# A graph and mixture-of-experts layer on one Trainium2 core: the last stage computes only each token's two experts

## The chip, the cores and the metric

The kernel runs on one core of one Trainium2 chip. The metric is the device time of one execution in microseconds (us). A core has TensorE (PE), VectorE (DVE), ScalarE (ACT), GpSimd (POOL) and SyncE (SP), and 16 DMA engines that all queues share.

## The reference, cut to what matters

N = 3125 nodes of D = 256 numbers, E = 50000 edges sorted by `dst`.

```python
xn = layernorm(x)
x = x + relu(segment_sum(edge_weight[:, None] * xn[dst], src, N) @ w_gnn) + linear_attention(xn)
z = layernorm(layernorm(x)) * gamma + beta          # 3125 tokens, 256 wide
top_vals, top_idx = top_k(z @ Wr + br, 2)           # 8 experts, 2 for each token
w = softmax(top_vals)
for e in range(8):
    h = gelu(z @ W1[e] + b1[e])                     # 256 -> 512
    y = y + (h @ W2[e] + b2[e]) * w_full[:, e]      # 512 -> 256, w_full is 0 for six of the eight
out = x + y
```

## The kernel before

**First part.** VectorE loads the edges (line 389), sorts each edge into one of NT = 25 tiles of T = 125 nodes, and gives it a slot: a tile has C = 17 blocks of 128 slots, 425 blocks in all. GpSimd writes the records of 19 x 17 = 323 edge columns into the DRAM tensor `slots` with one indirect DMA for each column (line 491). Beside it run two sweeps over the 25 tiles (normalisation, projections, attention), and at the end the other 68 columns are placed by one-hot matmuls on TensorE (line 797) and go to the DRAM tensor `placed`. The weights of all experts are split there into a high and a low fp32r half (`w1h`, `w1l`, `w2h`, `w2l`), which lie in SBUF for good.

**Last stage.** It begins with `stage2_done` (line 1131). Its tiles are taken in pairs, 12 pairs and one single tile. While pair p goes through the experts, pair p + 1 is summed:

- SP loads `slot_rec` and `slot_more` of a tile, DVE adds them (`records`), GpSimd gathers each of the 34 blocks of a pair with one indirect DMA (`gather`, line 516) into `rows`.
- ACT scales a block to its fp32r high half (`high_rows`, line 669), DVE makes the low half (`low_rows`, line 1162) and a one-hot matrix for up to six blocks (line 1156), and PE adds two matmuls a block (lines 825 and 826) into `agg`.
- `norms` gives x2 and z, `turn` transposes z, PE computes logits, DVE and ACT the gate values (`route`).
- For each of the 8 experts all 250 tokens of the pair are computed in split precision: 24 matmuls of 250 columns (`hidden`), gelu on ACT (line 679), halves `h_h` (line 685) and `h_l` (line 1244), 24 matmuls of 256 columns (`output`), and DVE adds the result times the gate (`add_y`, line 1258).

Each engine runs its own instruction stream in order; semaphores join them. The order of one pair on PE, ACT and DVE is written out by hand in `pair`.

## Time and profile before

| | |
|---|---|
| median of three runs | 1317.04 us (1315.56 to 1323.51) |
| span of the profiled execution, first to last instruction | 1310.7 us |
| median less that span | 6.3 us |
| busy: PE, weight loads, DVE, ACT, GpSimd | 985.6, 918.4, 877.2, 622.6, 778.7 us |
| mean granted TensorE clock | 0.916 of full speed |

The page gives busy time by engine, a strip of 40 slices, the DMA queues, the chain of work that ended last, groups by line, and DMA issues. The trace's own answers add timelines and busy time by stretch. A clock of 1.00 in them is TensorE at 2.4 GHz, 0.50 is 1.2 GHz. The profiled execution's own time is not given apart from its span.

### The profile page before, as it was taken

To read this page: it belongs to the slowest core of one execution; us is meant where nothing else is said; L and a number is where in the kernel's file an instruction comes from. 1 tells how busy PE (TensorE), PEld (TensorE's weight loads), DVE (VectorE), ACT (ScalarE), POOL (GpSimd) and SP (SyncE) were. 2 spreads that over 40 slices of the span, in tenths; PEclk is the share of its full clock that TensorE was granted. 3 is DMA by queue.
4 is the path that set the end of the run, shared out by engine and by line. 5 is a ranking of instruction groups with operands and counts; after the bars stand their busy time and mean duration, and the time that the engine had idled before them with its cause. 6 is when DMAs were issued, how large, how long until landed. Compare 5 with 4: busy or idle time off the path is not lost.

```text
span 1310.7 us, 25747 instructions
## 1 busy us (share of the span) xinstructions
PE 985.6 (75%) x7197; PEld 918.4 (70%) x7197; DVE 877.2 (67%) x2357; ACT 622.6 (48%) x1562; POOL 778.7 (59%) x757
## 2 busy tenths in 40 slices
PE   0002878876779000349999999999999999999998
PEld 0001666654578000239999999999999999999998
DVE  0997555556689000357778787877878788787652
ACT  0001343434379000236576566756657575665644
POOL 0057777777788777667565656556565555656000
PEclk9999999988789555559999999999999999999999
DMA  4200111136510010333333333233332323333000
GB/s 112 100 2 13 49 46 44 41 109 198 144 26 3 3 30 2 101 104 103 104 91 99 107 86 102 78 98 90 98 111 82 98 81 98 90 97 102 20 10 4
DMA packets 77953, 97.60 MB, mean 74 GB/s; under 512 B 33229, under 2 KB 61512, under 8 KB 77916
## 3 DMA queue, kind: packets, MB, share of 16 engines
q0 software_dynamic: 30736, 56.41, 15.8%
q10 hardware_dynamic: 26296, 23.20, 6.3%
q1 hardware_dynamic: 20884, 17.55, 4.4%
q8 instruction: 17, 0.28, 0.1%
q14 instruction: 20, 0.16, 0.0%
HBM read 81.24 MB, written 15.20 MB: 74 GB/s over the span
## 4 chain that ended last, share of the span: by engine, by line
PE 52%; POOL 26%; issue 10%; DVE 4%; DMA 3%; ACT 2%; SPq 1%; POOLq 1%; ACTq 0%; DVEq 0%
POOL slots L491 24%; PE yp L811 7%; PE yp L813 7%; PE yp L812 7%; PE hp L812 7%; PE hp L811 7%; PE hp L813 7%; PE agg L825 3%; PE agg L826 3%; POOL rows L516 2%; DVE seen L931 2%; ACT h L679 1%; DMA weight<-in_edge_weight 1%; PE misc L883 1%; SPq L391 1%
## 5 line engine op out<-in xcount | busy, mean ns | idle before, releaser
L516 POOL DMA_INDIRECT rows<-table,slot_col x425 | 430.3, 1013 | 261.6 <-issue 143.8
L491 POOL DMA_INDIRECT slots<-rec_buf x323 | 347.1, 1075 | 173.7 <-issue 173.4
L679 ACT ACTIVATE h<-hp,b_s 128x250 f32<-128x250 f32 (+1 forms) x416 | 167.3, 454 | 236.0 <-PE hp L813 236.0
L669 ACT ACTIVATE rows_h<-rows,slot_rec 128x256 fp32r<-128x256 f32 x425 | 180.4, 496 | 135.0 <-DMA rows<-table,slot_col 133.3
L813 PE MATMUL hp<-xf_h,w1l 128*128 128x250 f32 (+1 forms) x832 | 233.9, 281 | 0.0
L812 PE MATMUL hp<-xf_l,w1h 128*128 128x250 f32 (+1 forms) x832 | 233.4, 281 | 0.0
L811 PE MATMUL hp<-xf_h,w1h 128*128 128x250 f32 (+1 forms) x832 | 233.0, 280 | 0.0
L811 PE MATMUL yp<-w2h,h_h 128*125 128x256 f32 x800 | 226.6, 283 | 0.0
L812 PE MATMUL yp<-w2l,h_h 128*125 128x256 f32 x800 | 224.7, 281 | 0.0
L813 PE MATMUL yp<-w2h,h_l 128*125 128x256 f32 x800 | 224.7, 281 | 0.0
L825 PE MATMUL agg<-rows_h,onehot 128*125 128x256 f32 x425 | 119.5, 312 | 125.4 <-DVE rows L1162 125.3
L1244 DVE TENSOR_TENSOR h_l<-h,h_h 128x500 fp32r<-128x500 f32 (+1 forms) x208 | 134.1, 659 | 93.9 <-ACT h_h L685 88.5
L1162 DVE SCALAR_TENSOR_TENSOR rows<-rows,slot_rec,rows_h 128x256 fp32r<-128x256 f32 x425 | 176.9, 477 | 24.6 <-ACT rows_h L669 24.3
L825 PEld LDWEIGHTS agg<-rows_h,onehot 128*125 128x125 f32 x425 | 82.6, 194 | 137.0 <-issue 108.9
L812 PEld LDWEIGHTS hp<-xf_l,w1h 128*128 128x128 f32 x832 | 159.1, 191 | 0.0
L811 PEld LDWEIGHTS hp<-xf_h,w1h 128*128 128x128 f32 x832 | 158.8, 191 | 0.0
L813 PEld LDWEIGHTS hp<-xf_h,w1l 128*128 128x128 f32 x832 | 158.2, 190 | 0.0
L811 PEld LDWEIGHTS yp<-w2h,h_h 128*125 128x125 f32 x800 | 148.6, 186 | 4.3 <-issue 4.3
L812 PEld LDWEIGHTS yp<-w2l,h_h 128*125 128x125 f32 x800 | 148.6, 186 | 0.0
L813 PEld LDWEIGHTS yp<-w2h,h_l 128*125 128x125 f32 x800 | 148.6, 186 | 0.0
L685 ACT ACTIVATE h_h<-h 128x500 fp32r<-128x500 f32 (+1 forms) x208 | 126.1, 606 | 7.9
L826 PE MATMUL agg<-rows,onehot 128*125 128x256 f32 x425 | 111.1, 291 | 0.0
(177 smaller groups left out, 1521.5 us busy)
## 6 DMA issues: line engine op xcount, KB each, us to landing
stage<-in_L_ffn_W ACTq DMA_DIRECT2D x16, 512.0 KB, 5.2
rows<-table,slot_col POOLq DMA_INDIRECT x425, 2.8
x_in<-in_x ACTq DMA_DIRECT2D x50, 125.0 KB
slots<-rec_buf POOLq DMA_INDIRECT x323
extra<-zeros SPq DMA_DIRECT2D x4, 781.2 KB
table<-g_out ACTq DMA_DIRECT2D x25, 125.0 KB
mixed<-k_map ACTq DMA_DIRECT2D x25, 125.0 KB
mixed_in<-mixed SPq DMA_DIRECT2D x25, 125.0 KB
```

Of the source, the lines that this page charges most:

```text
L491: pool.indirect_dma_start(slots, bass.IndirectOffsetOnAxis(ap=rec_buf[:, b, c, 3:4].bitcast(I32), axis=0), rec_buf[:, b, c, :], None, boun ...
L516: pool.indirect_dma_start(rows[:, c, :].bitcast(F32), None, table, bass.IndirectOffsetOnAxis(ap=slot_col[:, b, c:c + 1], axis=0))\
L669: act.activation(rows_h[:, q % HIGH, :], rows[:, c, :].bitcast(F32), ACT.Copy, scale=slot_rec[:, b, c, 1:2]).then_inc(rows_high, 1)
L679: act.activation(h[:, c, 0:n], hp[:, e % 2, c, 0:n], ACT.Gelu, bias=b1_s[:, e, c:c + 1]).then_inc(h_set, 1)
L685: act.activation(h_h[:, e % 2, c - 1:c + 1, 0:n], h[:, c - 1:c + 1, 0:n], ACT.Copy).then_inc(h_high, 1)
L811: pe.matmul(o, lh, rh, start=start, stop=False)
L812: pe.matmul(o, lh, rl, start=False, stop=False)
L813: return pe.matmul(o, ll, rh, start=False, stop=stop)
L825: pe.matmul(agg[0:T, b, :], onehot[:, e % 2, i, :], rows_h[:, q % HIGH, :], start=c == 0, stop=False)
L826: pe.matmul(agg[0:T, b, :], onehot[:, e % 2, i, :], rows[:, c, :], start=False, stop=c == C - 1).then_inc(block_added, 1)
L1162: dve.scalar_tensor_tensor(rows[:, c, :], rows[:, c, :].bitcast(F32), slot_rec[:, b, c, 1:2], rows_h[:, (first + blocks.index((b, c))) % H ...
L1244: dve.tensor_tensor(h_l[:, e % 2, r, 0:n], h[:, r, 0:n], h_h[:, e % 2, r, 0:n].bitcast(F32), ALU.subtract).then_inc(h_split, 1)
```

## The change

**Experts.** All tokens no longer go through all experts. Every token's z is written twice, once for each of its two experts, to a DRAM tensor `routed`, which has a region of 26 x 128 rows for each expert; a row holds z, the gate value and the token's number (ROW = 258 words). The place in the region is a running rank, computed with small matmuls and DVE operations (`logits`, `rank`), 4 indirect DMAs from GpSimd a pair (`send`). Full blocks of 128 rows of one expert become slots, 56 in all; a table of slots is built after each pair (`start`, `table`). A slot is fetched by SP at an address read from the table, transposed, multiplied by one expert's weights (PE reads the expert's number into a register, before `hidden` and before `expert`: 1 + 6 matmuls of 512 columns, 1 + 12 of 256), and added to `out` in DRAM by an indirect DMA of GpSimd that accumulates (`give`). `out` gets x2 first. `full_slots(p)` says how many slots may be used after pair p: 0, 0, 4, 8, 12, 16, 20, 24, 28, 32, 36, 39 and, after the last one, 56. Before the last 17, the rest of each expert's last block is filled with rows of weight 0 (`fill`, nine DMAs from SP).

**Sums.** A block is added by one fp32 matmul; the one-hot matrix holds the edge weights (two DVE operations for up to six blocks, `hot`), and the high and low halves of the rows are gone. `rows` is a ring of 12.

**Order.** `stages()` gives each item a position in units of one block of the sum; every engine walks that one list, unrolled.

**Around it.** The placed sums stay in SBUF; the whole of `slots` is loaded once into `scattered` and added there once. The edges are loaded as 128 partitions of 390 and a last column of 80, instead of 127 partitions of 391 and a rest. b1 and b2 are loaded by rows and added by a matmul with a one-hot `pick` (`bias_rows`), in place of the element-wise load of b1.

```diff
+PAIRS = -(-NT // 2)
+PER_PAIR = 2 * C
+PART = 6
+RING = 12
+ROOM = 26 * P
+ROW = D + 2
+EMPTY_BLOCK = NE * ROOM // P
+SLOTS = (2 * N - NE) // P + NE
+BIAS = HID + D
+SPARE_TILES = 3
+XBUF = 6
+YBUF = 3
...
+def full_slots(p):
+    if p < 0:
+        return 0
+    if p == PAIRS - 1:
+        return SLOTS
+    return max(0, -(-(2 * 2 * T * (p + 1) - NE * (P - 1)) // P))
...
+    at, pos = [], 0
+    for p in range(PAIRS):
+        begin = p * PER_PAIR
+        for q in range(blocks_of(p)):
+            at.append((begin + q, 9, "sum", p, q))
+        for i in range(parts_of(p)):
+            at.append((begin + i * PART - 4, 0, "hot", p, i))
+        end = begin + blocks_of(p)
+        for d, name in ((0, "x2"), (1, "norm"), (6, "turn"), (8, "logits"), (12, "rank"), (14, "start"), (16, "table"), (19, "send"), (21, "landed")):
+            at.append((end + d, 1, name, p, 0))
+        lo, hi = full_slots(p - 1), full_slots(p)
+        pos = max(end + 27, pos)
+        for i, k in enumerate(range(lo, hi + 1)):
+            if k < hi:
+                if k == lo:
+                    at.append((pos - 1, 2, "turn_in", k, 0))
+                at.append((pos, 3, "hidden", k, 0))
+                if k + 1 < hi:
+                    at.append((pos + 2, 4, "turn_in", k + 1, 0))
+            if k > lo:
+                at.append((pos + 3, 5, "expert", k - 1, 0))
+                at.append((pos + 12, 6, "give", k - 1, 0))
+            if k < hi:
+                at.append((pos + 5, 7, "turn_hidden", k, 0))
+                at.append((pos - 5, 8, "fetch", k, 0))
+            pos += 6
...
-        rows = sb("rows", [P, C, D], F32R)
-        rows_h = sb("rows_h", [P, HIGH, D], F32R)
-        onehot = sb("onehot", [P, 2, PART, T], F32R)
-        slot_rec = sb("slot_rec", [P, 2, C, 4])
-        slot_more = sb("slot_more", [P, 2, C, 4])
-        slot_col = sb("slot_col", [P, 2, C], I32)
+        rows = sb("rows", [P, RING, D])
+        onehot = sb("onehot", [P, 2, PART, T])
...
-                sp.dma_start(t[0:P - 1, :], v[0:(P - 1) * J].rearrange("(p j) -> p j", p=P - 1)).then_inc(edges_in, 16)
-                sp.dma_start(t[P - 1:P, 0:LAST], v[(P - 1) * J:E].rearrange("(p j) -> p j", p=1)).then_inc(edges_in, 16)
+                sp.dma_start(t[:, 0:FULL], v[0:P * FULL].rearrange("(p j) -> p j", p=P)).then_inc(edges_in, 16)
+                with nc.allow_non_contiguous_dma(reason="the last 80 edges"):
+                    sp.dma_start(t[0:LAST, FULL:J], v[P * FULL:E].rearrange("(p j) -> p j", p=LAST)).then_inc(edges_in, 16)
...
+            sp.dma_start(scattered[:, :, :], slots_by_lane).then_inc(slots_in, 16)
+            sp.wait_ge(slots_set, 1)
...
+                if name == "table" and p == PAIRS - 1:
+                    sp.wait_ge(fill_set, 1)
+                    for e in range(NE):
+                        r = sp.value_load(end_at[0:1, e:e + 1], min_val=0, max_val=(NE - 1) * ROOM + N)
+                        sp.dma_start(routed[bass.ds(r, P), :], fill[:, e, :]).then_inc(fill_out, 16)
+                    sp.dma_start(routed[EMPTY_BLOCK * P:(EMPTY_BLOCK + 1) * P, :], fill[:, NE, :]).then_inc(fill_out, 16)
+                if name == "landed":
+                    sp.wait_ge(routed_set[p % 2], 16 * rows_sent(p))
+                if name == "fetch":
+                    k, u = p, update_of(p)
+                    sp.wait_ge(table_set, u + 1)
+                    if u == PAIRS - 1:
+                        sp.wait_ge(fill_out, 16 * (NE + 1))
+                    if k >= XBUF:
+                        sp.wait_ge(y_added, 16 * (k - XBUF + 1))
+                    r = sp.value_load(slot_at[0:1, k:k + 1], min_val=0, max_val=EMPTY_BLOCK * P)
+                    sp.dma_start(x_blk[:, k % XBUF, :], routed[bass.ds(r, P), :]).then_inc(x_blk_in[k % XBUF], 16)
...
+            for name, p, q in plan:
+                if name == "sum":
+                    x_ = p * PER_PAIR + q
+                    if x_ >= RING:
+                        pool.wait_ge(block_added, x_ - RING + 1)
+                    pool.indirect_dma_start(rows[:, x_ % RING, :], None, table,
+                                            bass.IndirectOffsetOnAxis(ap=slot_col[:, x_:x_ + 1], axis=0))\
+                        .then_inc(row_in[x_ % RING], 16)
+                if name == "send":
+                    pool.wait_ge(z_copied, p + 1)
+                    pool.wait_ge(to_row_set, p + 1)
+                    apart(pool, pool_passed)
+                    for b in range(tiles_of(p)):
+                        for k in range(2):
+                            pool.indirect_dma_start(routed, bass.IndirectOffsetOnAxis(ap=to_row[0:T, p % 2, b, k:k + 1], axis=0),
+                                                    z[0:T, p % 2, b, k, :], None).then_inc(routed_set[p % 2], 16)
+                if name == "give":
+                    k = p
+                    pool.wait_ge(y_set, k + 1)
+                    for b in range(2):
+                        pool.wait_ge(x2_stored[b], 16 * ((update_of(k) + 2 - b) // 2))
+                    if k:
+                        pool.wait_ge(y_added, 16 * k)
+                    apart(pool, pool_passed)
+                    pool.indirect_dma_start(out, bass.IndirectOffsetOnAxis(ap=x_blk[:, k % XBUF, D + 1:ROW].bitcast(I32), axis=0),
+                                            y[:, k % YBUF, :], None, bounds_check=N - 1, oob_is_err=True,
+                                            compute_op=ALU.add).then_inc(y_added, 16)
...
+                if name == "turn_in":
+                    act.wait_ge(x_turned, k + 1)
+                    if k >= 2:
+                        act.wait_ge(hidden_mm, k - 1)
+                    act.activation(x_h[:, k % 2, :, :], x_tp, ACT.Copy).then_inc(x_high, 1)
+                if name == "hidden":
+                    act.wait_ge(hidden_mm, k + 1)
+                    if k >= 2:
+                        act.wait_ge(h_turned, k - 1)
+                    act.activation(h[:, k % 2, :], h_p[k % 2], ACT.Gelu).then_inc(h_set, 1)
+                if name == "turn_hidden":
+                    act.wait_ge(h_turned, k + 1)
+                    if k >= 2:
+                        act.wait_ge(expert_mm, k - 1)
+                    act.activation(h_h[:, k % 2, :, :], h_tp, ACT.Copy).then_inc(h_high, 1)
+                if name == "expert":
+                    act.wait_ge(expert_mm, k + 1)
+                    if k >= YBUF:
+                        act.wait_ge(y_added, 16 * (k - YBUF + 1))
+                    act.activation(y[:, k % YBUF, :], y_p, ACT.Copy, scale=x_blk[:, k % XBUF, D:D + 1]).then_inc(y_set, 1)
...
+                if name == "sum":
+                    x_ = p * PER_PAIR + q
+                    b, c, part = q // C, q % C, q // PART
+                    if q == 0 and p:
+                        pe.wait_ge(agg_taken, 2 * p)
+                    if q % PART == 0:
+                        pe.wait_ge(onehot_set, p * parts_of(0) + part + 1)
+                    pe.wait_ge(row_in[x_ % RING], 16 * (x_ // RING + 1))
+                    pe.matmul(agg[0:T, b, :], onehot[:, (p * parts_of(0) + part) % 2, q % PART, :], rows[:, x_ % RING, :],
+                              start=c == 0, stop=c == C - 1).then_inc(block_added, 1)
...
+                if name == "turn_in":
+                    pe.wait_ge(x_blk_in[k % XBUF], 16 * (k // XBUF + 1))
+                    if k:
+                        pe.wait_ge(x_low, k)
+                    for c in range(KD):
+                        m = pe.transpose(x_tp[:, c, :], x_blk[:, k % XBUF, c * P:(c + 1) * P], ident[:, :])
+                    m.then_inc(x_turned, 1)
+                if name == "hidden":
+                    e = pe.value_load(slot_e[0:1, k:k + 1], min_val=0, max_val=NE - 1)
+                    pe.wait_ge(x_low, k + 1)
+                    if k >= 2:
+                        pe.wait_ge(h_set, k - 1)
+                    pe.matmul(h_p[k % 2], pick[:, k % 2, :], bias_rows[:, 0:HID], start=True, stop=False)
+                    for c in range(KD):
+                        high = w1h[:, bass.ds(e, 1), c, :].rearrange("p e n -> p (e n)")
+                        low = w1l[:, bass.ds(e, 1), c, :].rearrange("p e n -> p (e n)")
+                        pe.matmul(h_p[k % 2], x_h[:, k % 2, c, :], high, start=False, stop=False)
+                        pe.matmul(h_p[k % 2], x_h[:, k % 2, c, :], low, start=False, stop=False)
+                        m = pe.matmul(h_p[k % 2], x_l[:, k % 2, c, :], high, start=False, stop=c == KD - 1)
+                    m.then_inc(hidden_mm, 1)
+                if name == "turn_hidden":
+                    pe.wait_ge(h_set, k + 1)
+                    if k:
+                        pe.wait_ge(h_low, k)
                     for c in range(HC):
+                        m = pe.transpose(h_tp[:, c, :], h[:, k % 2, c * P:(c + 1) * P], ident[:, :])
+                    m.then_inc(h_turned, 1)
+                if name == "expert":
+                    e = pe.value_load(slot_e[0:1, k:k + 1], min_val=0, max_val=NE - 1)
+                    pe.wait_ge(h_low, k + 1)
+                    pe.wait_ge(spare_set, 1)
+                    if k:
+                        pe.wait_ge(y_set, k)
+                    pe.matmul(y_p, pick[:, k % 2, :], bias_rows[:, HID:BIAS], start=True, stop=False)
+                    for c in range(HC):
+                        high = w2h[:, bass.ds(e, 1), c, :].rearrange("p e n -> p (e n)")
+                        low = w2l[:, bass.ds(e, 1), c, :].rearrange("p e n -> p (e n)")
+                        pe.matmul(y_p, h_h[:, k % 2, c, :], high, start=False, stop=False)
+                        pe.matmul(y_p, h_h[:, k % 2, c, :], low, start=False, stop=False)
+                        m = pe.matmul(y_p, h_l[:, k % 2, c, :], high, start=False, stop=c == HC - 1)
+                    m.then_inc(expert_mm, 1)
...
+                if name == "hot":
+                    part = p * parts_of(0) + q
+                    lo, hi = p * PER_PAIR + q * PART, min(p * PER_PAIR + (q + 1) * PART, p * PER_PAIR + blocks_of(p))
+                    if part >= 2:
+                        dve.wait_ge(block_added, end_of_part(part - 2))
+                    now = onehot[:, part % 2, 0:hi - lo, :]
+                    s(dve.tensor_tensor(now, iota_row[:, :].unsqueeze(1).to_broadcast([P, hi - lo, T]),
+                                        slot_row[:, lo:hi].unsqueeze(2).to_broadcast([P, hi - lo, T]), ALU.is_equal))
+                    dve.tensor_tensor(now, now, slot_w[:, lo:hi].unsqueeze(2).to_broadcast([P, hi - lo, T]), ALU.mult).then_inc(onehot_set, 1)
...
+                        dve.memset(fill[:, :, :], 0.0)
+                        s(dve.scalar_tensor_tensor(spare[:, :], spare_f[:, :], lane[:, 0:1], many[:, :], ALU.subtract, ALU.mult))
+                        dve.tensor_copy(fill[:, NE, D + 1:ROW].bitcast(I32), lane[:, :])
+                        dve.tensor_tensor(fill[:, 0:NE, D + 1].bitcast(I32), spare_f[:, :], spare[:, :], ALU.subtract).then_inc(fill_set, 1)
...
+                if name == "turn_in":
+                    if k >= 2:
+                        dve.wait_ge(expert_mm, k - 1)
+                    dve.tensor_scalar(pick[:, k % 2, :], entries[:, 1, k:k + 1].to_broadcast([P // 4 + NE, P]), expert_row[0:P // 4 + NE, 0:1], None, ALU.is_equal)
+                    dve.wait_ge(x_high, k + 1)
+                    dve.tensor_tensor(x_l[:, k % 2, :, :], x_tp, x_h[:, k % 2, :, :].bitcast(F32), ALU.subtract).then_inc(x_low, 1)
+                if name == "turn_hidden":
+                    dve.wait_ge(h_high, k + 1)
+                    dve.tensor_tensor(h_l[:, k % 2, :, :], h_tp, h_h[:, k % 2, :, :].bitcast(F32), ALU.subtract).then_inc(h_low, 1)
```

## Rows read from the trace of the kernel before

**Rows 1.** Busy time by stretch: span, engines (instructions), granted TensorE clock, DMA share, GB/s.

```profile
85.00:360.00 275.00, 183.28 (x894) 144.03 (x894) 176.42 (x525) 94.70 (x266) 212.58 (x205) 0.93 0.29 77
...
425.00:512.00 87.00, 1.82 (x9) 1.29 (x8) 2.27 (x5) 0.66 (x3) 66.29 (x69) 0.52 0.06 13
...
529.00:592.00 63.00, 31.15 (x93) 21.81 (x94) 33.32 (x90) 21.31 (x42) 43.99 (x45) 0.50 0.37 107
592.00:1162.00 570.00, 567.44 (x4728) 559.16 (x4727) 460.62 (x1195) 368.22 (x850) 351.67 (x347) 1.00 0.34 96
...
1219.00:1276.00 57.00, 56.53 (x476) 55.68 (x475) 34.99 (x94) 29.61 (x69) 0.00 (x0) 1.00 0.03 10
1276.00:1310.70 34.70, 29.95 (x258) 29.19 (x256) 11.20 (x29) 14.77 (x45) 0.00 (x0) 0.98 0.02 5
```

**Rows 2.** Busy time by stretch, the first 20 us.

```profile
5.00:10.00 5.00, 0.00 (x0) 0.00 (x0) 0.00 (x0) 0.00 (x0) 0.00 (x0) 1.00 0.95 227
...
15.00:20.00 5.00, 0.00 (x0) 0.00 (x0) 0.00 (x0) 0.00 (x0) 0.00 (x0) 1.00 0.07 24
```

**Rows 3.** Timeline of the start: start us, duration us, engine, what, idle before it.

```profile
6.35 11.76 SPq L391 DMA_DIRECT2D dst_i<-in_dst  x1
...
34.44 0.52 DVE L916 COPY rec<-weight 128x391 f32<-128x391 f32 x1 [30.60 <-DMA weight<-in_edge_weight]
```

**Rows 4.** Timeline between the last scatter and the first gather.

```profile
522.02 0.97 POOL L491 DMA_INDIRECT slots<-rec_buf  x1 [0.30 <-issue]
524.38 0.06 DVE L1131 MEMSET mv<- 128x4 f32 x1 [95.39 <-DMA slots<-rec_buf]
525.58 0.36 SPq L439 DMA_DIRECT2D slot_rec<-slots  x1
...
529.33 0.98 POOL L516 DMA_INDIRECT rows<-table,slot_col  x1 [6.34 <-DVE slot_col L1142]
```

**Rows 5.** DMA issues: kind, size, median us from issue to landing.

```profile
rows<-table,slot_col POOLq DMA_INDIRECT x425, 2.8
...
placed<-sums SPq DMA_DIRECT2D x1, 850.0 KB, 4.1
```

**Rows 6.** Groups by line: count, busy us, mean ns, idle before, releaser.

```profile
L516 POOL DMA_INDIRECT rows<-table,slot_col x425 | 430.3, 1013 | 261.6 <-issue 143.8 <-PE agg L826 107.4 <-DVE slot_col L1142 10.4
...
L679 ACT ACTIVATE h<-hp,b_s 128x250 f32<-128x250 f32 (+1 forms) x416 | 167.3, 454 | 236.0 <-PE hp L813 236.0
...
L685 ACT ACTIVATE h_h<-h 128x500 fp32r<-128x500 f32 (+1 forms) x208 | 126.1, 606 | 7.9
```

**Rows 7.** Timeline of GpSimd and VectorE, first pair.

```profile
538.87 0.95 POOL L516 DMA_INDIRECT rows<-table,slot_col  x1 [0.30 <-issue]
...
540.00 0.93 DVE L1156 TENSOR_TENSOR onehot<-iota_row,slot_rec 128x750 fp32r<-128x750 f32 x1
540.12 1.63 POOL L516 DMA_INDIRECT rows<-table,slot_col  x1 [0.30 <-PE agg L826]
```

**Rows 8.** Timeline of GpSimd beside a long VectorE operation.

```profile
74.76 9.45 DVE L940 TENSOR_TENSOR seen<-seen,before 128x8925 f32<-128x8925 f32 x1
...
77.77 7.45 POOL L491 DMA_INDIRECT slots<-rec_buf  x1 [75.61 <-issue]
```

**Rows 9.** Timeline of TensorE, fp32 products, four records for two matmuls.

```profile
133.04 1.03 PE L757 MATMUL agg<-wv_s,xn_t 128*125 128x256 f32 x4
133.91 1.03 PE L757 MATMUL hp<-wg_s,xn_t 128*125 128x256 f32 x4
```

**Rows 10.** Timeline of TensorE in a full pair, two fp32r products.

```profile
966.40 0.28 PE L811 MATMUL yp<-w2h,h_h 128*125 128x256 f32 x1
966.51 0.28 PE L812 MATMUL yp<-w2l,h_h 128*125 128x256 f32 x1
```

**Rows 11.** Timeline of the first pair's normalisation and its transposes.

```profile
577.90 0.76 DVE L1174 TENSOR_TENSOR z<-agg,extra_in 125x256 f32<-125x256 f32 x2 [0.45 <-PE agg L826]
...
585.03 1.09 PE L834 MATMUL misc<-ident,z 125*128 125x125 f32 x4 [7.17 <-DVE z L1192]
```

745 lines of the change are left out of this document (348 added, 397 removed).

## The prediction

> **What bounds the kernel now.** I read the view of busy time by stretch first, since an average over the span mixes stages. In it [rows 1] three regimes follow each other. From 85 to about 512 us GpSimd issues scatters without a pause; TensorE stands still for the last 87 us of that (1.82 us busy), at half clock. From 529 to 592 us the first pair is summed at the pace of GpSimd's gathers, TensorE busy 31.15 of 63 us. From 592 us on TensorE is busy 567.44 of 570 us at full clock: ten pairs, 57.0 us each, and the last pair and the single tile after them (57.00 and 34.70 us) with no GpSimd work at all. GpSimd has 351.67 us of work in those 570. So the front is GpSimd's and the last stage is TensorE's. The second view is the start of the timeline [rows 3]: DVE waits 30.6 us for the edges.
>
> **The change part by part.**
>
> *Edges.* The stretches show it [rows 2]: from 5 to 10 us the DMA engines are 95% busy at 227 GB/s, from 15 to 20 us 7% at 24 GB/s, which is one engine of sixteen, while SP stands 11.76 us in the issue of one small load [rows 3]. I take this for the edge arrays, 127 partitions each, going through one engine. Three arrays of 200 KB over all engines, with half of 227 GB/s while ACT's weights ride beside them, take 5.3 us; with 1.1 us to the first issue and the 2.8 us of a gather [rows 5] for issue and landing they are there at 9.2 us in place of 34.4. DVE's sorting and GpSimd's scatters hang on that, and move ahead by 25.2 us (bounds 15 and 27). The zeros, which the scatters wait for as well, are queued behind the edges on SP and move with them. The element-wise b1 load goes too, which is in my favour.
>
> The Trainium skill (DMA: Bandwidth & Descriptors, "Why a DMA increments its semaphore by 16 and not by 1") gives the mechanism: a DMA is spread over the largest number up to 16 that divides its slowest dimension, so 127 partitions run on one engine and 128 on sixteen. By that rule the trace agrees, 7% being one in sixteen. The sum is the same with the rule or by the rows alone.
>
> *Handover.* From the last scatter's landing to the first gather takes 4.9 us now [rows 4], of which 1.2 are SP's register read, branch and issue. Then comes one load of 850 KB in place of two of 34 KB, 4.1 us as its mirror image [rows 5], four DVE additions over 425 columns, 0.53 us each at the rate of the one-hot operation (0.93 us for 750 columns, [rows 7]), some 1 us of small operations and GpSimd's start, 0.9. Sum 9.3, so 4.4 us later. First gather at 529.3 - 25.2 + 4.4 = 508.5 us.
>
> *What the experts cost TensorE.* Two of eight experts remain. fp32r products of 256 columns start 0.12 us apart [rows 10], two fp32 ones take 0.87 us [rows 9], so 0.435 each. A slot is 7 products of 512 columns (double the 256 ones less what is fixed, 0.22 each: 1.53 us), 13 of 256 (1.53) and 6 transposes. Four transposes take 1.09 us at half clock [rows 11], so about 0.1 apiece at full clock: 0.63. Slot: 3.7 us. A pair in the middle: 34 sums x 0.435 = 14.8, four slots 14.8, 2 us for logits and ranks: 32 us at full clock, against 57.0. TensorE stops being the bound if its clock holds.
>
> *What they cost GpSimd.* This is what comes next. A pair needs 34 gathers, 4 sends and 4 gives, 42 indirect DMAs. Two gathers with nothing in the way start 1.25 us apart [rows 7]; the mean duration is 1013 ns [rows 6], with the gap of 0.30 us 1.31 apart, in company with more DVE work than will be left. I take 1.28 (bounds 1.25 and 1.31). That is 53.8 us a pair. So most of TensorE's gain vanishes into a second engine at nearly the same pace: 57.0 becomes 53.8. Up to the last gather the list has 425 gathers, 11 pairs x 4 sends and 33 gives: 502 x 1.28 = 642.6 us. The last gather is at 1151 us.
>
> The rows of before have no accumulating DMA. Its issue can cost as little as a scatter, 0.97 [rows 4], or, if it takes a second set of descriptors, twice that; 33 times 1 us is 33 us, nothing below zero. I take the scatter's, the nearest row.
>
> A rule speaks against the DVE half of the change. In the trace a gather that starts 0.12 us after a one-hot operation of 0.93 us takes 1.63 us in place of 0.95 [rows 7], and a scatter beside a 9.45 us one takes 7.45 [rows 8]; there are now two such operations for every six gathers, 142 in all. If each cost 0.68 us, that is 97 us. But 87 of them and hundreds of other DVE operations raised the mean by only 0.06 us in 425 gathers, 27 us, since the blow falls only if it covers one moment of the gather. I leave it in the pitch. The Trainium skill (SBUF — State Buffer, "SBUF: two separate sides", the note on the "DVE blocks DMA" trap) calls this an exclusive lock on a port, held for the whole DVE instruction; by it the 97 us would be the price if the two streams locked in step.
>
> *Stalls of GpSimd in the middle.* `send` sits 19 blocks behind the pair's end, its ranks are asked of TensorE at 12; a block is 1.28 us, TensorE trails by the 2.8 us of landing, and DVE's rank step of some 15 operations of 0.2 us follows: ready at about 18. `give` is 9 blocks behind its product. Normalising takes 7.1 us [rows 11] on DVE, and the next `hot` stands behind it; the ring of 12 covers that. I count zero, with 2 us a pair as the bound (24 us). The ACT table, the sums' halves and the loads of SP are all beside this.
>
> *The tail.* 17 of 56 slots can only start after the last sum, and this is new: before, nothing but ordinary work of TensorE was left. From the last gather: landing 2.8, sum and x2 and norm of one tile about 5.5, turn, copy and logits 2, DVE 2.7, ranks behind one slot in TensorE's order 2.5, DVE's rank step with the `fill` memset 6, nine DMAs and eight register reads of SP about 7, their landing 2.5, first fetch 2.5, transposes and halves 2: about 36 us, within which slots 36 to 38 are done. All but the first term are estimates of mine from 0.2 us operations and the rows cited; bounds 28 and 48.
>
> Then the period of a slot. TensorE has 3.7 us of work; the register reads cost it twice up to 1.2 us (all of SP's step in [rows 4]), part of it hidden under queued products: I take 1.5 in all, period 5.2. The chain from `hidden` by gelu (512 columns, 0.67 from the 454 and 606 ns of [rows 6]), x halves, `expert` of the slot before and its transposes fits in that. The gives run one at a time: 0.3 for waits plus 2.8 as a gather, more if accumulating is slower; under 5.2 they hide. Low bound 3.9, high 8. 16 periods 83 us, and 11 for the last slot (products 3, gelu, transposes, halves 3, y 0.6, give and landing 4). Tail 36 + 83 + 11 = 130.
>
> The Trainium skill (DMA: Bandwidth & Descriptors, "Latency and other measured facts") puts a floor of about 600 ns on loading a register from memory; by that the two reads would be 1.2 us a slot and the sum 5 us lower.
>
> *Sum.* 508.5 + 642.6 + 130 = 1281 us of span, against 1310.7. The median stands 6.3 us above the span of the profile, so 1288 us. A change of 1% is about what a measurement of this kernel tells from none: under 1304 is faster, over 1330 slower.
>
> **The rivals.**
>
> *A, a better tail and no company on the port.* Pitch 1.25 (-15) and period 4.2 (-16): 1257 us. For it: DVE loses the rows' low halves. Against: the reads on TensorE.
>
> *B, GpSimd's waits bite.* In its strict order one late rank or product holds all gathers behind it: 2 us a pair, 24, and a tail of 6 us a slot, 13: 1325 us. For it: 18 against 19 blocks is little. It decides from where TensorE trails GpSimd by more than the landing.
>
> *C, accumulation is dear.* Slower than before: the give costs 2 us to issue (33 us more up to the last gather) and 6 us to land, so that the one-at-a-time chain, 8.3 us, sets the tail in place of TensorE (16 x 3.1 = 50): 1371 us. It decides from where a give's round trip passes 5.2 us. No row speaks for it or against it, except that a gather lands in 2.8.
>
> *D, the clock falls.* TensorE now has gaps. A pair is 32 us at full clock plus some 6 us of reads; GpSimd's 53.8 us are reached at a mean clock of 0.67. In the sweeps, busy 183 of 275 us, it was 0.93; in the first pair, half busy, 0.50 [rows 1]. At 0.6 in the middle a pair is 59.3 us, +69 over 12.5, and the tail +35: 1392 us. A stage with 38 of 53.8 us of work is nearer to the sweeps.
>
> *E, DVE and GpSimd in step*, +97: 1385 us.
>
> *F, the edges come no sooner*, since ACT's weights hold the engines: +15, 1303, inside the first case's edge.
>
> **How the numbers follow.** The forecast (1268 to 1304) 0.40, A 0.16, B 0.20, C 0.11, D 0.09, E and other stalls 0.04. The likeliest is 1288. From A's time less some, 1245, to 1350, which takes in B and the cheaper half of C, holds eight in ten. Faster by over 1%: the forecast and A, 0.56. Within 1%: most of B, 0.21. Slower: the rest, 0.23.
>
> **What would show it.** The first DVE copy near 9 us; the last scatter near 497; the first gather near 508; GpSimd busy without gaps from there to about 1151, gathers 1.25 to 1.31 apart; TensorE about two thirds busy at a clock over 0.8; sends without idle time ahead of them; after the last gather some 36 us to slot 39 and then one slot in 5.2 us. Wrong it would be by a give that takes 2 us or lands in over 5, by idle time of GpSimd before `send` or `give`, by TensorE at half clock, or by a tail of another length than 130 us.

## The result and the profile after

The changed kernel takes 1498.45 us (median of 3 runs, 1498.08 to 1504.55), the kernel before 1317.04. The ratio is 1.138, 95% interval 1.133 to 1.143: 13.8% slower, where 1288 us was forecast, and outside the range (1245 to 1350). The profiled execution has a span of 1502.7 us; it is the longest of the three (1504.55), so spans below lie up to 10 us further apart than the medians (192.0 us between the two kernels' spans, 181.4 between their medians).

I cut every span at two instants, the start of the first gather and the start of the last. That gives three stretches, and all comparisons below are made in them:

| kernel | first gather at | first to last gather | last gather to end | span |
|---|---|---|---|---|
| before | 529.3 | 684.6 | 96.8 | 1310.7 |
| forecast | 508.5 | 642.6 | 130 | 1281 |
| after | 512.1 | 835.5 | 155.2 | 1502.7 |

The first stretch came within 4 us of the forecast, the second holds 193 us of the miss and the third 25.

The view of busy time by stretch of the kernel after has the columns of [rows 1]:

```profile
85.00:360.00 275.00, 200.34 (x926) 156.82 (x927) 165.33 (x568) 102.32 (x296) 211.65 (x209) 0.88 0.29 80
...
575.00:1347.00 772.00, 507.99 (x2036) 361.33 (x2035) 295.24 (x943) 83.27 (x174) 491.95 (x454) 0.76 0.37 94
1400.00:1502.70 102.70, 86.12 (x477) 65.82 (x475) 22.83 (x52) 34.56 (x72) 29.89 (x20) 0.97 0.30 45
```

In the long middle nothing is full: TensorE is busy 508 of 772 us and GpSimd 492. Two engines at two thirds, neither the bound by its own work, is the picture of engines that wait for each other.

The start and the handover, in the timeline of after (start us, duration us), answer to [rows 3] and [rows 4]:

```profile
9.84 0.52 DVE L1054 COPY rec<-weight 128x391 f32<-128x391 f32 x1 [6.11 <-DMA weight<-in_edge_weight]
...
498.88 0.97 POOL L633 DMA_INDIRECT slots<-rec_buf  x1 [0.30 <-issue]
501.24 0.06 DVE L1268 MEMSET mv<- 128x4 f32 x1 [89.36 <-DMA slots<-rec_buf]
502.46 0.35 SPq L559 DMA_DIRECT2D scattered<-slots  x1
507.05 0.91 DVE L1275 TENSOR_TENSOR slot_row<-scattered,sums 128x425 f32<-128x425 f32 x1 [5.74 <-DMA scattered<-slots]
...
512.06 0.99 POOL L659 DMA_INDIRECT rows<-table,slot_col  x1 [12.21 <-DVEq L1285]
```

GpSimd's groups of after (count, busy us, mean ns, idle before and releasers) answer to [rows 6]:

```profile
L659 POOL DMA_INDIRECT rows<-table,slot_col x425 | 433.6, 1020 | 141.5 <-issue 109.8 <-PE bank L954 19.5 <-DVEq L1285 12.2
...
L678 POOL DMA_INDIRECT out<-y,x_blk x56 | 89.1, 1592 | 226.5 <-PE bank L954 130.8 <-DMA out<-y,x_blk 46.6 <-ACT y L844 34.9
L668 POOL DMA_INDIRECT routed<-z,to_row x50 | 62.3, 1245 | 45.9 <-issue 32.9 <-DVE to_row L1376 11.2 <-PE bank L954 1.5
```

The gathers are what they were (1020 ns in place of 1013). The gives stand idle for 226.5 us in all. Of those, 130.8 in 22 gives are put down to TensorE's sums; a give waits for `y` and not for a sum, so the name says only that TensorE was at work last. What held TensorE stands in the view of waits, for TensorE (what waited for what: us in total, times, longest):

```profile
PE bank L954 <- DMA rows<-table,slot_col: 226.7, 101, 108.9
PE bank L1003 <- DMA x_blk<-routed: 124.3, 10, 14.2
```

The first row is harmless: TensorE is ahead and waits for gathers. The second is a loss of 12.4 us, once in each of ten pairs: the transposes of a slot wait for its block. One such place, in the timeline of SP, TensorE and GpSimd:

```profile
1031.97 0.34 SPq L576 DMA_DIRECT2D out<-x  x1
1032.35 0.42 SPq L567 DMA_DIRECT2D mixed_in<-mixed  x1
1032.82 0.55 SPq L568 DMA_DIRECT2D extra_in<-extra  x1
1036.16 1.97 SPq L595 DMA_DIRECT2D x_blk<-routed  x2
1036.49 0.94 POOL L659 DMA_INDIRECT rows<-table,slot_col  x1 [0.30 <-issue]
...
1045.29 0.69 PE L1003 MATMUL bank<-ident,x_blk 128*128 128x128 f32 x2 [13.39 <-DMA x_blk<-routed]
...
1051.65 1.60 POOL L678 DMA_INDIRECT out<-y,x_blk  x1 [14.22 <-PE bank L954]
```

and the same place in the chain of work that ended last (start us, us, what):

```profile
1031.18 0.77 DVE x L1308 x2
1032.82 0.55 SPq L568
1033.47 2.26 SPq L594
1036.16 9.08 DMA x_blk<-routed
1045.29 0.69 PE bank L1003 x2
```

This reads as follows. In the order of `stages()` a fetch stands 5 positions ahead of its slot; for the third and fourth fetch of a pair that is 34 and 40 blocks behind the pair's end, and so behind the next pair's `x2` item. SP goes through the list in order: it waits until x2 is computed (1031.95), issues the store of x2 and two loads, 750 KB in all, reads its register, and issues the fetch at 1036.16. The fetch lands 9.1 us later, where the median is 2.3. TensorE has the slot's transposes next in its own order and stands still for 13.4 us; every product behind them is late; GpSimd comes to a `give` whose `y` isn't there and holds all gathers back for 14.2 us. The loss goes round three engines, each in strict order.

### The profile page after: what moved, and what is told of

The parts are those of the page before. It is cut to its first block, busy times and chain, and to the rows that moved or that the text cites. A ratio compares the mean times of both kernels' runs of the same rounds, so it can differ in the third digit from the quotient of the medians.

```text
span 1502.7 us, 16522 instructions
## 1 busy us (share of the span) xinstructions
PE 916.8 (61%) x3910; PEld 673.8 (45%) x3910; DVE 659.1 (44%) x1979; ACT 279.2 (19%) x737; POOL 936.3 (62%) x870
## 4 chain that ended last, share of the span: by engine, by line
POOL 28%; PE 21%; DMA 19%; issue 18%; DVE 10%; SPq 3%; POOLq 1%; ACT 0%; DVEq 0%; ACTq 0%
POOL slots L633 22%; DMA rows<-table,slot_col 8%; PE bank L954 8%; DMA x_blk<-routed 6%; POOL rows L659 4%; DMA out<-y,x_blk 4%; PE bank L1035 2%; DVE seen L1069 1%; PE bank L1014 1%; SPq L594 1%; PE bank L1037 1%; PE bank L1036 1%; PE bank L1016 1%; PE bank L1015 1%; PE bank L1010 1%
## 5 line engine op out<-in xcount | busy, mean ns | idle before, releaser
L659 POOL DMA_INDIRECT rows<-table,slot_col x425 | 433.6, 1020 | 141.5 <-issue 109.8
L954 PE MATMUL bank<-rows,onehot 128*125 128x256 f32 x850 | 317.0, 490 | 238.9 <-DMA rows<-table,slot_col 226.7
L633 POOL DMA_INDIRECT slots<-rec_buf x323 | 348.7, 1080 | 147.6 <-issue 98.1
L954 PEld LDWEIGHTS bank<-rows,onehot 128*125 128x125 f32 x850 | 175.6, 236 | 325.0 <-DMA rows<-table,slot_col 159.4
L678 POOL DMA_INDIRECT out<-y,x_blk x56 | 89.1, 1592 | 226.5 <-PE bank L954 130.8
L1296 DVE TENSOR_TENSOR onehot<-iota_row,slot_row 128x750 f32<-128x750 f32 (+1 forms) x75 | 66.8, 891 | 172.3 <-PE bank L954 172.2
L1003 PE MATMUL bank<-ident,x_blk 128*128 128x128 f32 x112 | 25.7, 317 | 124.3 <-DMA x_blk<-routed 124.3
L668 POOL DMA_INDIRECT routed<-z,to_row x50 | 62.3, 1245 | 45.9 <-issue 32.9
L1035 PE MATMUL bank<-w2h,h_h 128*128 x224 | 84.1, 375 | 0.0
L1036 PE MATMUL bank<-w2l,h_h 128*128 x224 | 76.6, 342 | 0.0
L891 PE MATMUL bank<-w_in,xn_t 128*125 128x256 f32 x300 | 76.4, 409 | 0.0
L1037 PE MATMUL bank<-w2h,h_l 128*128 x224 | 76.4, 341 | 0.0
L1298 DVE TENSOR_TENSOR onehot<-onehot,slot_w 128x750 f32<-128x750 f32 (+1 forms) x75 | 67.3, 898 | 2.6
## 6 DMA issues: line engine op xcount, KB each, us to landing
w_in<-in_L_ffn_W ACTq DMA_DIRECT2D x16, 512.0 KB, 5.2
```

The source lines that it names most:

```text
L633: pool.indirect_dma_start(slots, bass.IndirectOffsetOnAxis(ap=rec_buf[:, b, c, 3:4].bitcast(I32), axis=0), rec_buf[:, b, c, :], None, boun ...
L659: pool.indirect_dma_start(rows[:, x_ % RING, :], None, table, bass.IndirectOffsetOnAxis(ap=slot_col[:, x_:x_ + 1], axis=0))\
L668: pool.indirect_dma_start(routed, bass.IndirectOffsetOnAxis(ap=to_row[0:T, p % 2, b, k:k + 1], axis=0), z[0:T, p % 2, b, k, :], None).then ...
L678: pool.indirect_dma_start(out, bass.IndirectOffsetOnAxis(ap=x_blk[:, k % XBUF, D + 1:ROW].bitcast(I32), axis=0), y[:, k % YBUF, :], None, ...
L891: m = pe.matmul(o[0:T, :], xn_t[:, b, k, :], w[:, k, :], start=k == 0, stop=k == KD - 1)
L954: pe.matmul(agg[0:T, b, :], onehot[:, (p * parts_of(0) + part) % 2, q % PART, :], rows[:, x_ % RING, :], start=c == 0, stop=c == C - 1).th ...
```

## The experiments

The texts on record name their theories by letters. T is this circle, with SP's order as its cause. U, or rival A in the run e5, is TensorE at its low clock. V is the issue cost of gives and sends. G says that GpSimd's own issues are the floor once the circle is cut. W, which came up later, says that the sends stand too few blocks behind the pair's end. Intervals are of the ratio to the kernel before, measured beside each run; kernels without one ran once. Runs of one kernel lie up to 12 us apart (1373.9 to 1386.1 in e1), so a difference of a few microseconds between two rows says little. In the last column are GpSimd's waits at sends and at gives between the first and the last gather, beyond the 0.31 us that stand ahead of any issue, added up from the timeline.

| kernel | time us | ratio | first gather | first to last | tail | waits at sends, gives |
|---|---|---|---|---|---|---|
| after | 1498.5 | 1.133 to 1.143 | 512.1 | 835.5 | 155.2 | 17.9, 124.0 |
| e1_fetch_early | 1381.2 | 1.042 to 1.053 | 510.5 | 724.8 | 146.1 | 16.4, 16.1 |
| e2_store_late | 1392.5 | 1.053 to 1.061 | 510.3 | 726.4 | 155.2 | 19.9, 17.2 |
| e3_before_edges | 1290.4 | 0.977 to 0.984 | 504.4 | 684.5 | 98.3 | |
| e4_no_add | 1483.5 | 1.122 to 1.131 | 512.0 | 815.0 | 152.9 | 17.8, 127.1 |
| e5_high_only | 1372.5 | | 509.6 | 723.2 | 137.9 | 17.2, 11.4 |
| e6_all_moved | 1388.6 | 1.051 to 1.059 | 509.7 | 734.0 | 142.0 | 40.9, 0 |
| e8_early_no_add | 1345.5 | | 511.6 | 714.1 | 117.9 | 18.4, 21.8 |
| e9_early_no_add | 1363.9 | | 511.0 | 708.9 | 142.1 | 12.9, 20.2 |
| e10_send_late | 1347.4 | 1.020 to 1.025 | 510.3 | 685.1 | 151.1 | 2.6, 0 |
| e11_loads_on_act | 1453.5 | | 510.4 | 786.7 | 154.7 | 12.8, 80.2 |
| e12_split_120_5 | 1437.8 | 1.089 to 1.096 | 509.5 | 777.9 | 155.7 | 14.2, 73.9 |

**Fetches ahead of x2 (e1).** Only the order of the list is changed:

```
-                at.append((pos - 5, 8, "fetch", k, 0))
+                at.append((pos - 5 if p == PAIRS - 1 else end + 22 + 2 * (k - lo), 8, "fetch", k, 0))
```

> All fetches of a pair's slots are put ahead of the next pair's x2 item in SP's order (22, 24, 26 and 28 blocks behind the pair's end in place of 22, 28, 34 and 40); nothing else moves. Theory T (the third fetch of a pair stands in SP's order behind the wait for x2, and its bytes behind 750 KB of store and loads; TensorE then stands still at turn_in, and GpSimd at give): TensorE's wait for x_blk, 124.3 us in 10 pairs, falls under 20 us, GpSimd's stretch from the first to the last gather falls from 835.5 us by 8 to 13 us in each of 10 pairs, to about 720, and the kernel comes to 1370 to 1420 us. Rival U (TensorE at 0.6 to 0.86 of its clock is the bound): the idle time turns up elsewhere and the kernel stays above 1470. Rival V (the gives of 1.6 us and sends of 1.25 us are the loss): 1480 or more, since their count doesn't change.

One line brings 117 us. The stretch loses 110.6 us, of which 107.9 are waits at gives. The times to landing of all fetches, in the rows of SP's line L595, after first and e1 second (the last number is the longest):

```profile
DMA to landing us min/median/max: 1.9/2.3/10.2
```

```profile
DMA to landing us min/median/max: 2.0/2.3/3.4
```

TensorE's waits for a fetched block, 124.3 us in after, are gone. Theory T holds; U and V expected more than 1470.

**Store and loads behind the fetches (e2).** SP's part of the `x2` item is done at `rank`, 12 blocks later:

```
-                if name == "x2":
+                if name == "rank":
                     n = tiles_of(p)
                     lo, hi = 2 * p * T, (2 * p + n) * T
                     sp.wait_ge(x2_set, 2 * p + n)
```

> SP's store of x2 and the two loads for the next pair are moved from the x2 item to the rank item, 12 blocks later, so behind all fetches of the pair before; the fetches stay where they are. Theory T: as with the early fetches, 1370 to 1420 us, and the median time from a fetch to its landing stays at 2 to 3 us without the 8 to 9 us ones. If only the landing behind 750 KB counted and not the wait for x2, the early fetches would gain as much as this one; if only the wait for x2 did, this one would be the same too: together they say that SP's order is the place, and the time of the issues in the traces says which part is how large. Rivals U and V: above 1470.

The other way of undoing the same order gives the same stretch, 726.4 against 724.8. It is 11 us slower, 9 of them in the tail. There the move of the fetches does one thing more: in e1 slot 38's fetch goes out 20.4 us after the last gather, ahead of the nine fills in SP's list, while in e2 and in after it stands behind them (43.5 and 42.9 us). The part on the tail comes back to this.

**Edges alone on the kernel before (e3).**

```
-LAST = E - (P - 1) * J
+FULL = E // P
+LAST = E - P * FULL
...
-                sp.dma_start(t[0:P - 1, :], v[0:(P - 1) * J].rearrange("(p j) -> p j", p=P - 1)).then_inc(edges_in, 16)
-                sp.dma_start(t[P - 1:P, 0:LAST], v[(P - 1) * J:E].rearrange("(p j) -> p j", p=1)).then_inc(edges_in, 16)
+                sp.dma_start(t[:, 0:FULL], v[0:P * FULL].rearrange("(p j) -> p j", p=P)).then_inc(edges_in, 16)
+                with nc.allow_non_contiguous_dma(reason="the last 80 edges"):
+                    sp.dma_start(t[0:LAST, FULL:J], v[P * FULL:E].rearrange("(p j) -> p j", p=LAST)).then_inc(edges_in, 16)
...
```

(The memsets of the unused places at the end of the three edge arrays move with it.)

> The kernel before with the edge loads over 128 partitions alone (390 or 391 edges a partition as in the change). Theory: the loads' landing is on the path through DVE's first stage and GpSimd's scatters, so the kernel before gains what the changed kernel's trace shows for its first scatter, 24.7 us: 1290 to 1295 us. Rival: the last scatter isn't the end of stage 2 in the kernel before, or the stage is given back in the DMA queues: 1317.

24.6 us faster than the kernel before beside it (1315.0), or 1.6 to 2.3%, all of it in the first stretch (24.9 in the profile). It beats both kernels. Its timeline:

```profile
9.21 30.67 ACTq L540 DMA_DIRECT2D b_s<-in_L_ffn_b  x1
10.16 0.52 DVE L918 COPY rec<-weight 128x391 f32<-128x391 f32 x1 [6.43 <-DMA weight<-in_edge_weight]
```

ScalarE's element-wise load of 30.67 us is still there; the first copy comes at 10.16 us with it and at 9.84 us without it in after.

**Gives without the addition (e4).** The output lacks x2 and one of each token's two products.

```
-    bounds_check=N - 1, oob_is_err=True, compute_op=ALU.add)
+    bounds_check=N - 1, oob_is_err=True)
```

> The gives write y over the rows of out and don't add to them: the addition to x2 and to the other expert's product is left out; all waits stay. Theory V (the addition is dear): the issue falls from 1.60 to about 0.97 us, and the round trip in the tail from 4.75 to under 4.2: 30 to 45 us less in all, 1455 to 1470. Theory T: the pairs' stall stays, since it is a stall of the fetch; at most the tail gains, 10 us. If the addition costs nothing in either place: 1498.

```profile
L678 POOL DMA_INDIRECT out<-y,x_blk x56 | 56.2, 1003 | 239.3 <-PE bank L953 133.9 <-ACT y L843 93.1 <-issue 9.2
```

The addition costs 589 ns in each issue (1592 to 1003). The stretch of the profile gains 20.5 us for 33 gives, the median of the whole 15 us, less than the 30 to 45 expected: in the tail gives now wait for `y` and the 10 us hoped for there don't come (155.2 to 152.9). The waits at gives stay, 127.1 us. Dear, but not the cause.

**TensorE's work cut (e5, on e1).** Of each three products one stays, and with the others the low halves of input and weights are left out:

```
-    pe.matmul(h_p[k % 2], x_h[:, k % 2, c, :], high, start=False, stop=False)
-    pe.matmul(h_p[k % 2], x_h[:, k % 2, c, :], low, start=False, stop=False)
-    m = pe.matmul(h_p[k % 2], x_l[:, k % 2, c, :], high, start=False, stop=c == KD - 1)
+    m = pe.matmul(h_p[k % 2], x_h[:, k % 2, c, :], high, start=False, stop=c == KD - 1)
...
-    pe.matmul(y_p, h_h[:, k % 2, c, :], high, start=False, stop=False)
-    pe.matmul(y_p, h_h[:, k % 2, c, :], low, start=False, stop=False)
-    m = pe.matmul(y_p, h_l[:, k % 2, c, :], high, start=False, stop=c == HC - 1)
+    m = pe.matmul(y_p, h_h[:, k % 2, c, :], high, start=False, stop=c == HC - 1)
```

> The kernel with the early fetches, with 12 of the 18 narrow matmuls of each slot left out (only the high half of the input by the high half of the weights is multiplied, so the low halves are left out of the result; every transpose, copy, half and transfer stays). It asks what bounds the stretch from the first to the last gather once the fetches are early (724.8 us). Theory G (GpSimd's own issues: 425 gathers, 48 sends, some 40 gives, with their 0.30 us between, about 710 us, and 15 us of waits): the stretch stays at 700 to 725 us though TensorE loses some 190 us of work. Rival A (TensorE's work at its low clock): the stretch falls under 680. The tail: 56 slots' chain is TensorE's, or that of gives waiting for gives: if the second, gives stay 4.7 us apart; if the first, they would come under 4 us apart but for the other.

Two rows of busy time by stretch, of e1 and of e5:

```profile
575.00:1235.00 660.00, 499.83 (x2018) 349.74 (x2017) 293.65 (x938) 82.76 (x172) 489.61 (x453) 0.80 0.42 110
```

```profile
575.00:1232.00 657.00, 483.01 (x1625) 318.71 (x1624) 295.36 (x943) 83.26 (x172) 488.41 (x452) 0.70 0.42 110
```

393 products fewer, and the stretch is 723.2 us against 724.8. The granted clock, a mean of stretches at 1.2 and at 2.4 GHz, is lower, 0.70 in place of 0.80, and TensorE's busy time falls only by 17 us; neither matters, as GpSimd sets the pace. Rival A is out for this stretch. I had written that TensorE would lose some 190 us of work. That was too much to begin with: at the spacings of the prediction (0.22 and 0.12 us at full clock) 12 products in each of 33 slots are about 61 us, an estimate. And what is left ran at a lower clock: the fp32 products of the sums have records of 555 ns in place of 498.

**Three more items moved (e6, on e1).** The move of e2, and

```
-    at.append((pos + 12, 6, "give", k - 1, 0))
+    at.append((pos + 15, 6, "give", k - 1, 0))
-    at.append((2 * PER_PAIR + 24 + 3 * e, 2, "spare", e, 0))
+    at.append((2 * PER_PAIR + 14 + 6 * e, 2, "spare", e, 0))
```

> On the kernel with the early fetches: SP's store and loads at the rank item, gives 15 in place of 12 positions behind their slot, and the eight spare steps 6 blocks apart from the second pair's end on, in place of 3 blocks apart in the third's. The three waits that are left in the stretch are thereby covered: 13.7 us once at the third pair's sends (the spare steps on DVE and TensorE), 20 us at gives, 1 us at loads. Theory G: the stretch falls from 724.8 to about 700 us, the kernel to 1350 to 1362 us, and no further, so it stays slower than the kernel before by 30 us or more. Rival: gaps that are closed reopen at the rings of 12 rows and 3 products, and it stays at 1375 to 1385.

A miss: the stretch is 9 us longer, not 25 shorter, and the kernel is no faster than e1. The give waits went to 0 as meant, and the sends' rose from 16.4 to 40.9. In the view of waits of e6, from 560 to 1240 us:

```profile
POOL routed L668 <- issue: 52.8, 39, 8.0
...
POOL out L678 <- issue: 8.2, 27, 0.3
```

"Issue" is a wait whose releaser the profile doesn't name. Of e1's 16.4 us, 13.4 stand once, ahead of the third pair's sends; from the fourth pair on, up to the last gather, its sends don't wait at all, while in e6 every pair's do (1.1 to 8.0 us). In e1 a late give, ahead of the send in the list, had given the ranks the time they needed; with the gives out of the way GpSimd reaches the send earlier and waits there. This pointed to the 19 blocks between the pair's end and its send.

**Sends 3 blocks later (e10, on e6).**

```
-        for d, name in ((0, "x2"), (1, "norm"), (6, "turn"), (8, "logits"), (12, "rank"), (14, "start"), (16, "table"), (19, "send"), (21, "landed")):
+        for d, name in ((0, "x2"), (1, "norm"), (6, "turn"), (8, "logits"), (12, "rank"), (14, "start"), (16, "table"), (22, "send"), (24, "landed")):
...
-        pos = max(end + 27, pos)
+        pos = max(end + 30, pos)
...
+                at.append((pos - 5 if p == PAIRS - 1 else end + 25 + 2 * (k - lo), 8, "fetch", k, 0))
...
```

(`pick` is also followed by a step wait.)

> On the kernel with all three moved (stretch 734.0 us, of it 40.9 of waits at sends beyond the usual 0.3 and none at gives): sends, the landed item, fetches and the slots' positions all 3 blocks later (22, 24, 25 and 30 behind the pair's end), and one more step wait at pick. If the sends wait for ranks because 19 blocks are too few (theory W: latency from the pair's last gather to its ranks, some 26 us, against 19 gathers of 1.28 us and whatever gives lie between), the 40.9 us fall under 12 and the stretch comes to 695 to 708 us, the kernel to 1345 to 1362 us. Rival: GpSimd's waits come back at gives or rings, and it stays at 1375 or more. Either way the kernel before, at 1315, isn't reached, since 694 us of issues on GpSimd and a tail of 142 are left.

```profile
POOL routed L668 <- issue: 13.9, 37, 1.0
POOL out L678 <- issue: 9.8, 32, 0.3
```

Theory W holds: 19 blocks were too few for the ranks once nothing else holds GpSimd back. (Fetches, slots and a step wait moved with the sends; I didn't separate them.) The stretch is 685.1 us, better than the 695 to 708 expected, since the gathers are also shorter (986 ns against 1001 in e6) and one give has moved behind the last gather. No wait of note is left on GpSimd: this is the floor of its own issues, and it happens to be the same as the 684.6 us that the kernel before spends there, where TensorE sets the pace. What is left against the kernel before is the tail: -19.1 (start) + 0.4 (stretch) + 54.3 (tail) = 35.6 us between the two spans.

**The addition and TensorE together (e8), and the addition alone (e9).** e8 was meant to be e1 without the addition, but was built from e5: it leaves out both the addition and the low halves. e9 is the single change.

> The early fetches with gives that write and don't add (the addition to x2 and to the other product is left out). Theory G: GpSimd's stretch falls by what 40 gives save in issue, 0.6 us each, so from 724.8 to about 700 us. In the tail the gives wait for y and come 4.9 us apart as in the run without the addition, so the tail stays within 5 us of 146. If the stretch doesn't fall, GpSimd isn't what bounds it.

> The kernel with the early fetches and gives that write and don't add (the addition to x2 and to the other expert's product is left out), all products of the slots in place: the run e8_early_no_add was made from the kernel with the high halves alone, so it left both out, and this one is the single change. The give's issue is 0.6 us shorter: 33 gives in the stretch from the first to the last gather save 20 us, of which the waits for ranks at the sends may take back up to the half, as there (723.2 to 714.1 us): 705 to 716 us from 724.8. Tail: with the addition gone and TensorE's products in place, gives wait for y, 4.9 us apart, and the tail stays within 6 us of 146; it fell to 118 only where both were gone. If it falls under 130, the addition alone bounds the tail.

One row of each tail: the give's start, its duration and its wait, e5, e9, e8.

```profile
1336.84 1.54 POOL L678 DMA_INDIRECT out<-y,x_blk  x1 [3.26 <-DMA out<-y,x_blk]
```

```profile
1339.04 0.97 POOL L678 DMA_INDIRECT out<-y,x_blk  x1 [3.96 <-ACT y L843]
```

```profile
1335.63 0.97 POOL L678 DMA_INDIRECT out<-y,x_blk  x1 [2.42 <-DMA out<-y,x_blk]
```

With the addition and light TensorE work, gives are mostly 4.7 us apart and most wait for the one before to land. Without it and with all products they are 4.9 apart and wait for `y`. With both gone, 3.4 apart. So the tail of the changed kernel has two chains of nearly one period side by side. Taking either away gives 2 to 8 us (the addition 155.2 to 152.9 and 146.1 to 142.1, the products 146.1 to 137.9), which is no more than runs of one kernel differ by; only both together give 28 (146.1 to 117.9). Of these 28, 21.0 are in the 16 periods; another 6.1 are ahead of slot 39's give, and are there with the lighter products alone too (61.4 us from the last gather in e1, 55.3 in e5 and in e8). In the stretch, e9 gains 15.9 of the 20 us.

**Why the fetch lands late (e11, e12).** In e11 the same store and the loads of `rest` are issued by ScalarE, behind its own wait for x2, while SP waits for x2 as before:

```
     sp.wait_ge(x2_set, 2 * p + n)
-    sp.dma_start(out[lo:hi, :].rearrange("(b t) n -> t b n", t=T), x2[0:T, p % 2, 0:n, :]).then_inc(x2_stored[p % 2], 16)
-    if p + 1 < PAIRS:
-        rest(p + 1)
... (and in ScalarE's list)
+    act.wait_ge(x2_set, 2 * p + n)
+    act.dma_start(out[lo:hi, :].rearrange("(b t) n -> t b n", t=T), x2[0:T, p % 2, 0:n, :]).then_inc(x2_stored[p % 2], 16)
... (and the two loads)
```

> On the changed kernel as it is: SP still waits for x2 at its x2 item, but the store of x2 and the two loads for the next pair are issued by ScalarE, so that the third fetch of a pair stands behind the wait alone and not behind 750 KB in the same queue. If the landing of 8 to 9 us came of the order in the queue, it is 2 to 3 us now, and TensorE's wait at turn_in falls from 12.4 us a pair to about 3 to 5; the kernel comes to 1400 to 1425 us. If it came of the DMA engines being shared, the landing stays at 6 us or more, the wait at 8 or more, and the kernel above 1450. With SP's wait for x2 as the whole cause it would stay at 1490.

The rows of the fetch's line from 925 to 960 us in e11:

```profile
L592 SPq DMA_DIRECT2D x_blk<-routed x2: 332/332/333, 934.1 to 937.3; - x2
...
DMA to landing us min/median/max: 7.7/8.3/8.8
```

The fetch goes out 0.7 us after the store in place of 4.2, and takes as long to land as before. A queue of its own doesn't help the landing; the bytes meet further down. What the move brings is SP's time for the three issues: TensorE's ten waits fall from 124.3 to 90.1 us in all. In the changed kernel, while TensorE waits, the stretches read:

```profile
1036.00:1040.00 4.00, 0.00 (x0) 0.00 (x0) 1.51 (x5) 0.00 (x0) 1.13 (x2) 0.50 0.78 231
1040.00:1044.00 4.00, 0.00 (x0) 0.00 (x0) 0.00 (x0) 0.00 (x0) 0.00 (x0) 0.50 0.33 109
```

For the last half of the landing the DMA engines are 33% busy at 109 GB/s, as if five of sixteen had all the work. e12 leaves the order alone and splits the store and, in the same way, the two loads, 125 partitions each:

```
-    sp.dma_start(out[lo:hi, :].rearrange("(b t) n -> t b n", t=T), x2[0:T, p % 2, 0:n, :]).then_inc(x2_stored[p % 2], 16)
+    for a, b in ((0, 120), (120, T)):
+        sp.dma_start(out[lo:hi, :].rearrange("(b t) n -> t b n", t=T)[a:b], x2[a:b, p % 2, 0:n, :]).then_inc(x2_stored[p % 2], 16)
```

> On the changed kernel as it is: the store of x2 and the two loads for the next pair, 125 partitions each, are each issued as two, over 120 and over 5 partitions (six issues in SP's queue in place of three, some 1.3 us more). In the changed kernel's trace the DMA engines are 33% busy at 109 GB/s while TensorE waits for the fetch that stands behind them: five or six engines of sixteen. If these 750 KB run on five engines because 125 is divisible by 5 and by nothing larger up to 16, then 120 partitions take fifteen, 750 KB are through in some 4 us, and the landing of the third fetch falls from 9.1 to 3 to 5 us; TensorE's wait for x_blk falls from 12.4 us a pair to 7 to 10 (the wait for x2 in SP's order and 1.3 us of issues stay), and the kernel comes to 1440 to 1475 us. If the 8 to 9 us came of the amount of bytes, landing and time stay: 1490 to 1505.

TensorE's wait in the view of waits of e12, and then the row of its fetch line:

```profile
PE bank L1005 <- DMA x_blk<-routed: 76.4, 10, 8.6
```

```profile
DMA to landing us min/median/max: 1.9/2.3/4.9
```

The same bytes, three more issues, and the kernel is 60 us faster (1437.8, just under the 1440 to 1475 expected). So the 12.4 us a pair are 4.8 of bytes on few engines (12.4 to 7.6) and 7.6 of SP's order, which e1 and e2 remove with the rest; of these, e11 puts 3.4 on SP's issues of the store and the loads (12.4 to 9.0). The Trainium skill (DMA: Bandwidth & Descriptors, "Why a DMA increments its semaphore by 16 and not by 1") would have told it: the number of engines is the largest up to 16 that divides the slowest dimension, which is 5 for 125 partitions and 15 for 120. By that the trace agrees, 5 of 16 being 31%. The Trainium skill (DMA: Bandwidth & Descriptors, "Issuing engines are not separate DMA queues") also says that DMAs end on the same 16 engines and interleave there, whichever engine issued them; e11's landing agrees, 7.7 to 8.8 us in the row above.

## Why the prediction was wrong, by its own steps

*Edges.* Right: the first copy at 9.84 us (forecast 9.2), the first scatter 24.7 us earlier (25.2); alone the edges are worth 24.6 us of the whole (e3). The last scatter is only 23.1 us earlier (522.02 to 498.88), as the 323 scatters took 1080 ns each and not 1075. Rival F is out: the edges came in time with ACT's weight loads beside them. *Handover.* 10.8 us against 9.3. The four additions take 0.91 us each and not 0.53: I took the rate of the one-hot operation, 0.93 us for 750 columns [rows 7]. Each of these reads the placed sums at a step of 4 numbers; that this is the reason isn't tested. First gather at 512.1, 3.6 late, 2.1 of it from the scatters and 1.5 from the handover.

*What the experts cost GpSimd.* The count was exact, 425, 44 and 33, the price too low. Without waits, a gather is 1.32 us with the 0.30 ahead of it, not 1.28 (17.7 us in all); a send 1.55, not 1.28 (11.9); a give 1.92, not 1.28 (21.0). Together 51 us. For the sends I had taken a gather's duration without a reason; the give's I had called unknown, with 33 us as its upper bound, and taken the lower end. Rival C's mechanism was there in a smaller size: 1.59 us and not 2 to issue, and a chain of 4.7 us and not 8.3.

*Stalls of GpSimd in the middle.* **This is the step that failed.** I counted zero with 24 us as the bound, and it was 142: 124.0 at gives, 17.9 at sends. The sentence "the ACT table, the sums' halves and the loads of SP are all beside this" holds the error. I had checked each item against its producer (send against ranks, give against product) and never walked SP's list in order, where a fetch 5 positions early is in truth behind a wait for x2 and behind 750 KB. I had also used the rule on divisors for 127 partitions, in the same text, and had not applied it to the 125 partitions of the store and the loads in the loop. The 17.9 us at the sends are mostly one place, 13.1 of them ahead of the third pair's sends. There the `spare` steps, which my terms leave out, stand in VectorE's order between the logits and the ranks, and VectorE waits 4.60 us in the last of them for TensorE; the same place in e1's timeline, where 13.4 us are lost at it:

```profile
689.13 1.63 DVE L1407 TENSOR_SCALAR y<-lane_row,other_rank,others 125x128 f32<-125x128 f32 x6
...
695.36 0.17 DVE L1412 COPY spare_f<-bank 128x8 f32<-128x8 f32 x1 [4.60 <-PE bank L995]
```

"Ready at about 18" against 19 was short as well, but the late gives hid it; in e6, without them, the sends wait 40.9 us, and at 22 blocks, in e10, 2.6. Rival B named the mechanism, strict order, at 2 us a pair; it was 11.

*What the experts cost TensorE, and the clock.* TensorE stopped being the bound, as said. Its clock was 0.76 and not over 0.8. Rival D would have read the slow result as its own, since the clock is lower than forecast. e1 at 0.80, and e5 at 0.70 with fewer products, take the same time for the stretch: TensorE doesn't set its length once the fetches are early, and the kernel after, busy 508 of 772 us at 0.76, had time to spare too. That the clock fell because of the waits fits these rows; no run separates the two. Rival E, DVE and GpSimd in step, isn't there: the gathers' mean rose by 7 ns with two one-hot operations to six gathers (their median is 957 ns, 946 before). The Trainium skill (SBUF — State Buffer, "SBUF: two separate sides") calls the port locked by such operations; here all that is seen of it is that 40 of the 425 gathers take 1.3 to 1.8 us, where 18 did before.

*The tail.* 155.2 against 130. The period of a slot was 4.92 us against 5.2 (16 periods, 78.6 against 83), and was set by TensorE's round through ScalarE and VectorE and by the gives' landings at once. The ramp, from the last gather to slot 39's give, was 71.0 us against 43 (the 36 and the 11 less the landing of 4). The nine fills began 33.3 us after the last gather where my terms add up to 21.5, as the single tile's ranks came late (its first send at 30.7), and took 8.7 us in place of 7; slot 39's fetch went out at 45.7 in place of 31.5.

And I had slots 36 to 38 done by then; they were not, by the fault of the middle once more. Slot 38's fetch, 5 positions ahead of its slot, stands behind the last pair's `table` item in SP's list, and so behind the nine fills. Two fetches go out ahead of the fills, at 1364.49 us and just after it; slot 38's goes out at 1390.43, TensorE stands still at its transposes, and slot 36's output product is behind them:

```profile
1364.49 1.83 SPq L595 DMA_DIRECT2D x_blk<-routed  x2
1380.87 8.25 SPq L583 DMA_DIRECT2D routed<-rows  x8
...
1390.43 24.91 SPq L595 DMA_DIRECT2D x_blk<-routed  x7
...
1393.29 0.69 PE L1003 MATMUL bank<-ident,x_blk 128*128 128x128 f32 x2 [6.42 <-DMA x_blk<-routed]
...
1398.89 1.62 POOL L678 DMA_INDIRECT out<-y,x_blk  x1 [17.94 <-ACT y L844]
```

Then the output products of slots 36, 37 and 38 stand ahead of slot 39's transposes, with the clock at 0.50 (1.2 GHz) from 1380 to 1400 us. In e1 three fetches go out ahead of the fills, 17.7, 19.3 and 20.4 us after the last gather, and the ramp is 61.4 us; in e2, where slot 38's is behind them as in after, it is 71.2. So SP's order costs another 10 us here.

The sum of the misses: 3.6 + 51 + 142 + 25 = 222 us, the distance from 1281 to 1502.7. One step was wrong and didn't matter: the 6.3 us added from span to median. In every execution on record here whose span is given, of either kernel, the time is 1.7 to 1.9 us more than its own span; the 6.3 compared a median with the span of a shorter execution. And had the stalls been zero, the kernel would still not have been faster: e10, with next to none, is 2.2% slower than before. The forecast of a gain rested on a gather, a send and a give at one price, and on the tail.

Not tried: a tail without its ramp, and whether fp32 sums alone would help the kernel before.

## What to carry to other kernels

When work is moved onto lists that several engines walk in order, walk each list, the DMA issuer's above all, and ask of every item what it stands behind, not only what it needs. Look at the number of partitions of every transfer that shares a moment with an urgent one: 125 is a slow number, 120 and 5 a fast pair. A wait that is taken away shows the one behind it (give, then send), so after each move read the waits again; and a change in many parts is worth taking apart, since here its smallest part alone made the kernel 2% faster while the whole made it 13.8% slower.

## What the runs showed of the hardware

- An indirect DMA that adds to its rows takes 1.59 us of GpSimd, one that writes them 1.00; gives one at a time are 4.7 us apart with the addition (e5) and 3.4 without (e8).
- A send of 125 rows of 1032 bytes mostly takes 1.18 to 1.24 us to issue, a plain give of 128 rows of 1024 bytes 0.97 to 1.02, a gather 0.95.
- A fetch of 129 KB right behind 750 KB on 125 partitions lands in 8 to 10 us, alone in 2.3; from which queue the 750 KB are issued makes little difference (7 to 9 us), and splitting them into 120 and 5 partitions brings it to 5 or less.
- TensorE with a fifth of its products gone was granted a lower clock (0.70 against 0.80), and its busy time fell by 3% (e5 against e1).
